# Audio tower on one core: the filler products behind tile 0's gate inputs are taken out

### What does this kernel compute?

```python
# patches of x (64 batches x 10 patches x 256 features), x is (64, 750, 2)
h = layernorm(patches @ tok_W + tok_b, eps=1e-3) * gamma + beta
# LSTM over the 10 patches, state 128, batch 64
gates = layernorm(h) @ W_ih.T + b_ih + b_hh + h_prev @ W_hh.T   # i, f, g, o
c = sigmoid(f) * c + sigmoid(i) * tanh(g);  h_t = sigmoid(o) * tanh(c)
h = h + lstm_out
# mixture of 8 experts, 2 per token, all 8 computed and weighted
xf = layernorm(h)
logits = relu(xf @ gw1 + gb1) @ gw2 + gb2
w, idx = top_k(softmax(logits), 2);  w = softmax(w)
h = h + sum over e of combine[:, e] * (gelu(xf @ we1[e] + be1[e]) @ we2[e] + be2[e])
```

### What was edited?

The six calls of `warm` behind `gate_inputs(0)` go: 25 + 12 + 2 + 2 + 25 + 5 = 71 products. The 12 and 10 products ahead of them stay, and every other instruction keeps its order.

```diff
@@ -534,18 +534,12 @@
             project(3)
             gate_inputs(0)
             project(4)
-            warm(25)
             recur(0, 1)
             turn_xn(1, "xn", 0)
-            warm(12)
             gate_inputs(1)
-            warm(2)
             turn_h(0, "xn", 1)
-            warm(2)
             recur(1, 0)
-            warm(25)
             turn_xf(0, "h", 0)
-            warm(5)
             recur(1, 1)
             gate_hidden(0)
             turn_xn(2, "xf", 0)
```

### What does the profiler show before the change?

How to read it: one execution, slowest core, us unless ns; L and a number is a source line. 1 busy time by engine, 2 the same in 40 slices (tenths; PEclk the granted TensorE clock), 3 DMA queues, 4 the chain that set the end, 5 groups by cost and what they waited for, 6 DMA issues and landing times.

```text
span 67.8 us, 2154 instructions
## 1 busy us (share of the span) xinstructions
PE 61.9 (91%) x710; PEld 56.8 (84%) x710; DVE 51.1 (75%) x261; ACT 45.0 (66%) x151; POOL 13.5 (20%) x39
## 2 busy tenths in 40 slices
PE   1999999899899999999999999999999999999600
PEld 0594499899689998999989999989999899989500
DVE  4128779998988998999988996957898389737700
ACT  0254177697577988979997667797977974786000
POOL 5303320532851172505000120101030000000000
PEclk9999999999999999999999999999999999999998
DMA  0898999300000000000001000000000100000000
GB/s 0 277 337 225 406 292 346 152 0 5 0 0 0 10 0 5 0 0 10 0 0 39 5 0 0 10 26 13 0 0 3 50 0 0 5 17 21 10 14 24
DMA packets 1979, 3.90 MB, mean 58 GB/s; under 512 B 165, under 2 KB 941, under 8 KB 1968
## 3 DMA queue, kind: packets, MB, share of 16 engines
q1 hardware_dynamic: 1674, 3.43, 15.2%
q10 hardware_dynamic: 294, 0.33, 1.5%
HBM read 3.44 MB, written 0.33 MB: 55 GB/s over the span
## 4 chain that ended last, share of the span: by engine, by line
PE 80%; DVE 9%; issue 2%; POOL 1%; ACT 1%; DVEq 0%; POOLq 0%
PE y L519 23%; PE gate_ps L394 6%; PE hid L489 6%; PE hid L428 5%; PE hid L430 5%; PE hid L429 5%; PE lg_ps L363 4%; DVE res L1153 4%; PE cb_ps L466 2%; PE gate_ps L408 2%; PE y L354 2%; PE gate_ps L412 2%; PE cb_ps L394 2%; PE hid L327 2%; PE turn_ps L382 2%
## 5 line engine op out<-in xcount | busy, mean ns | idle before, releaser
L769 ACT ACTIVATE hidT<-hid,cols_sb 128x128 f32<-128x128 f32 x80 | 23.7, 361 | 4.4 <-PE hid L430 3.7
L519 PE MATMUL y<-we_sb,hidT 128*128 128x128 f32 x144 | 21.5, 282 | 0.0
L519 PEld LDWEIGHTS y<-we_sb,hidT 128*128 128x128 f32 x144 | 18.3, 192 | 0.1
L1153 DVE SCALAR_TENSOR_TENSOR res<-y,comb,res 128x128 f32<-128x128 f32 x36 | 12.4, 346 | 1.9 <-PE y L519 1.0
L428 PE MATMUL hid<-xf_hi,we_hi 128*128 128x128 f16 x64 | 12.1, 219 | 0.0
L430 PE MATMUL hid<-xf_hi,we_lo 128*128 128x128 f16 x64 | 12.1, 219 | 0.0
L429 PE MATMUL hid<-xf_lo,we_hi 128*128 128x128 f16 x64 | 12.1, 219 | 0.0
L275 POOL TENSOR_TENSOR rstd<-ve,neg_half 128x1 f32<-128x1 f32 x10 | 6.1, 610 | 10.6 <-DVE ve L956 5.6
L363 PEld LDWEIGHTS lg_ps<-idle 128*128 128x128 f16 x93 | 6.5, 106 | 1.5 <-issue 1.4
L363 PE MATMUL lg_ps<-idle 128*128 128x128 f16 x93 | 7.1, 231 | 0.0
L428 PEld LDWEIGHTS hid<-xf_hi,we_hi 128*128 128x128 f16 x64 | 6.5, 101 | 0.3 <-ACT hidT L769 0.2
(11 more groups left out here) (147 smaller groups left out, 129.6 us busy)
## 6 DMA issues: line engine op xcount, KB each, us to landing
we_sb<-we SPq DMA_DIRECT2D x3, 512.0 KB, 7.0
we_sb<-we SPq DMA_DIRECT2D x1, 544.0 KB, 4.4
first_sb<-first SPq DMA_DIRECT2D x1, 352.0 KB, 3.1
cols_sb<-cols SPq DMA_DIRECT2D x1, 336.5 KB, 3.6
out<-res SPq DMA_DIRECT2D x5, 64.0 KB
whh_sb<-whh ACTq DMA_DIRECT2D x1, 256.0 KB, 3.5
xrest_sb<-xrest SPq DMA_DIRECT2D x1, 256.0 KB, 3.4
tokb_sb<-tokb ACTq DMA_DIRECT2D x1, 64.0 KB, 2.8
```

Of the source, the lines that this page charges most:

```text
L519: mm = pe.matmul(expert_out(t, e), hidT[e % 4][:, j, :], we2_sb[:, e, j, :], start=j == 0, stop=j == 1)
L769: a = nc.scalar.activation(hidT[e % 4][:, j, :], hid_ps[e % 2][:, j * P:(j + 1) * P], ACT.Gelu, bias=cols_sb[:, c:c + 1], scale=W1_BACK if ...
L1153: nc.vector.scalar_tensor_tensor(res[:, t, :], expert_out(t, e), comb[:, t % 2, e:e + 1], res[:, t, :], ALU.mult, ALU.add).then_inc(S[f"ac ...
```

### How fast was the old version?

| what | value |
|---|---|
| median of 3 runs | 70.92 us (69.64, 70.95, 70.92) |
| the profiled execution's own time | 69.84 us |
| its span in the trace | 67.8 us |
| granted TensorE clock, mean | 0.996 |
| busy: TensorE / VectorE / ScalarE / GpSimd | 61.9 / 51.1 / 45.0 / 13.5 us |
| filler products (L363) | 93, 7.1 us busy |
| chain that ended last | TensorE 80%, VectorE 9%, issue 2% |

### What did the forecast say?

From 11.3 to 18.8 us it took the chain round the LSTM's first steps and tile 0's layer norm as the bound, then TensorE to about 60 us. Sum: 70.9 - 0.1 + 1.6 = 72.4 us, range 70.4 to 73.8.

### Faster or slower?

Change in run time: +1.6%.

| what | before | after |
|---|---|---|
| median | 70.41 us of 4 runs (69.64 to 70.95) | 71.34 us of 4 runs (70.91 to 72.41) |
| ratio after to before | | 1.0156, 95% interval 1.0098 to 1.0214 |
| the profiled execution's own time | 69.84 us | 71.27 us |
| its span | 67.8 us | 69.2 us |
| granted TensorE clock, mean | 0.996 | 0.975 |

The kernel became 1.1 us slower (0.0156 of 70.41) by doing 71 products less. (Ratios in this document are formed from executions within 1.5% of the fastest of the same kernel, which leaves out the run of 72.41 us.)

A forecast was written before the change was run, and what follows sets the result against it.

The forecast's parts named there:

- That the clock falls: TensorE, near 16 to 19.5 us: without fillers, work at half share slightly likelier than not fails to hold 2.4 GHz.
- Removed work off the path: Between 11.3 and 18.8 us: almost none of the 71 fillers, some 4.0 us of TensorE work, lies on the path.
- the 3.5 forecast: Between 11.3 and 18.8 us: without fillers TensorE works about 3.5 of those 7.3 us.
- The 0.1 us given back: Round the transpose of h: two fillers delay the layer norm's chain by 0.11 us; removal gives back 0.1 us.
- The price of the fall: Near 16 to 19.5 us: 3 to 4 us of TensorE-bound work at half rate, losing 1.5 to 2 us; 1.6 summed.
- The base: Whole kernel: the time before the change, put at 70.9 us in the sum.
- The rival: TensorE's clock holds at 2.4 GHz, no gap matching the end's idle stretch; 70.8 us; chance of within 2% is 0.45.

### Why was the prediction right in direction and where its sum was off?

The prediction was 72.4 us, between 70.4 and 73.8, with over 2% slower (0.50) slightly likelier than within 2% (0.45). Measured were a median of 71.34 us and a ratio of 1.6% slower, with an interval from 1.0 to 2.1%: the direction was right, and the likelier of the two outcomes did not come by the ratio, though the interval just reaches it.

- **The main cause: TensorE's clock.** Without fillers the granted clock falls to half, 1.2 GHz, near 18.9 us and stays there till 22.3 us in the traced execution. That is the very stretch in which the first expert products and tile 2's gate inputs make TensorE the bound. Eight of those products take 1.91 us instead of 1.06, and the chain from the router's first product to the third expert's first products 4.12 us instead of 2.54. Putting back 25 fillers ahead of the transpose of xf, and nothing else, kept the clock at 1.00 in that stretch of the trace and brought the time back (ratio to the kernel before 1.0024, interval 0.9976 to 1.0071). Putting back the 41 ahead of them instead left the clock's fall and the loss (1.0221, interval 1.0146 to 1.0295).
- **That the clock falls: right, in part by luck.** The prediction took a fall as slightly likelier than none; the one fall that it had on record lay behind the last work of the kernel. It sized the stretch by the 4 us that TensorE took to speed up at the start, and 3.4 us came of it. It left the place open from 16 to 19.5 us; the fall came at 18.9 us, where TensorE becomes the bound. Elsewhere it can cost less: of the kernel with the 25 fillers alone, five executions whose mean clock fell to the same 0.975 took only 0.3 us more than the other four, at a place that was not seen.
- **Removed work off the path: right.** The prediction held that the 71 products, some 4.0 us, cost almost no time, because TensorE would wait there anyway. From gate inputs 0 to the router's first product it was 8.95 us with them (9.87 to 18.82) and 8.96 without (9.71 to 18.67). Without them TensorE worked 3.6 us from 11.3 to 18.8 us, as the 3.5 forecast; that stretch is 7.5 us long, not 7.3.
- **The 0.1 us given back: missed.** The prediction let the two fillers ahead of the transpose of h delay the layer norm by 0.11 us. The transpose did start 0.07 us earlier (5.48 us after the start of gate inputs 0 instead of 5.55), but the record gives it 0.33 us instead of 0.28, VectorE's sum that reads it came only 0.02 us earlier (5.85 against 5.87), and the layer norm's output starts 7.58 us after gate inputs 0 in both. That term is nought.
- **The price of the fall: right for an execution that has it, too high for the mixture.** 1.6 us were forecast, taken from 3 to 4 us of TensorE-bound work at half rate. The traced execution shows 3.4 us at 0.50 and a loss of 1.58 us. But by the ratio the time grew by only about 1.1 us: one of the four executions of the changed kernel shows a mean clock of 1.0 and took 70.91 us, while two with 0.975 took 71.27 and 71.42 and the fourth, with 0.963, 72.41. With the 41 early fillers back, where all four executions have mean clocks of 0.961 to 0.975, the loss was 2.2%, some 1.5 us. The prediction treated the fall as something that a kernel has or has not; it is something that an execution has or has not. Why the execution without a fall took no less than 70.91 us was not traced; it lies inside the spread of the kernel before.
- **The base: too high by 0.5 us.** The forecast added to 70.92 us, the median of three. In 28 of its 30 executions the kernel before took 69.63 to 70.95 us, in two 71.57 and 71.83, and its median beside the changed kernel was 70.41.
- **The rival**, that the clock holds since no gap is as long as the idle stretch at the end of the kernel, was wrong in its condition: the changed kernel's longest gap is 1.69 us, and the clock fell. With the waits cut to 0.6 us by nine fillers it still fell (0.50 from 20.0 us on in the trace). How long the longest gap is doesn't settle it: with the 25 fillers alone an earlier wait of 1.25 us stayed, and the clock held in that trace. How much TensorE had worked over the stretch before does bear on it, since these 25 products, 1.4 us, held the clock where nine spread over the gaps, 0.5 us, did not. Nor does the place of the clock's rise at the start decide it: in these two traces it is nearly the same, 6.50 us where the clock held and 6.38 where it fell. What would have kept it up at the least was not measured.

The Trainium skill, page "TensorE: Matmul & The Clock Gate", section "What's actually happening", says that the slow clock is the default and activity releases it, and that only the two levels occur. The traces agree: the record shows 1.00 and 0.50 and nothing else where a window lies wholly on one side of a change. The Trainium skill, same page, section "Wait — 56ns, not 53.3ns?", gives 106 to 107 ns and 55 to 56 ns for products of 128 columns at the two levels. The kernel before agrees: ahead of the rise the 12 fillers from 2.71 us take 1.28 us until the next product starts, 107 ns each, and behind it the 25 from 11.31 us take 1.41 us, 56 ns each.

```profile
3.99 0.77 PE L340 MATMUL hid<-first_sb 128*128 128x128 f32 x2
...
12.72 0.20 PE L408 MATMUL gate_ps<-h_hi,whh_hi 128*128 128x64 f16 x1
```

### What carries over to other kernels?

Idle time of TensorE in a latency-bound stretch was not free here, since a TensorE-bound stretch follows: look at the granted clock of the stretch behind the gap, not of the gap alone (the fall came 1.2 us behind the end of the 1.69 us wait). Filler products that ended before the awaited operand arrived cost nothing (8.95 us over the stretch with all 71, 8.96 without). The 25 ahead of the place where TensorE becomes the bound were enough to bring the time back; with these alone the mean clock still fell to 0.975 in five of nine executions, at 0.3 us. Such an effect comes in some executions and not in others, so read the clock of every execution before a single trace is taken for the kernel.

### What did the runs show of the hardware that was not expected?

The rise of the clock at the start moves between executions, and with it the start of the chain. It lies about the two products of 512 columns at L354, ahead of all fillers that were taken out or put back, so the program up to there is the same in all kernels. These products took 1.09 us in the kernel after, 1.47 us in the kernel before, and 2.01 us, wholly ahead of the rise, in the kernel without the first 37 fillers. The first change of the clock record says the same: 5.22, 5.86 and 7.30 us. TensorE's timeline of the kernel before, then of the one without the first 37 fillers:

```profile
4.97 1.47 PE L354 MATMUL y<-rows_sb,pick 128*128 128x512 f32 x2
6.28 0.72 PE L363 MATMUL lg_ps<-idle 128*128 128x128 f16 x10
...
7.06 1.10 PE L358 MATMUL y<-cols_sb 128*128 128x512 f32 x2
```

```profile
2.71 1.49 PE L363 MATMUL lg_ps<-idle 128*128 128x128 f16 x12
...
5.03 2.01 PE L354 MATMUL y<-rows_sb,pick 128*128 128x512 f32 x2
6.83 0.95 PE L363 MATMUL lg_ps<-idle 128*128 128x128 f16 x10
...
7.82 1.10 PE L358 MATMUL y<-cols_sb 128*128 128x512 f32 x2
...
10.62 1.16 PE L394 MATMUL gate_ps<-xnT,wih_mixed 128*128 128x128 f32 x8
```

In the latter the ten fillers begin at 6.83 and take 0.95 us where the same ten take 0.72 in the kernel before, and gate inputs 0 start at 10.62 us, 0.75 us later than in the kernel before (9.87); the span is 68.6 us against 67.8. The spread of most executions of the kernel before, 69.63 to 70.95 us, is somewhat wider than this; that its longer executions have this cause was not traced. The profile's column of the granted clock shows 1.00 from the first microsecond in all of these traces: ahead of the first change of the record it doesn't tell the level, and the durations do.
